# Routing plan folded into the stage before it, and expert tiles described behind each scatter-addition

## The edit

`plan` is no longer a stage. Its counting matmul, its VectorE arithmetic and its padding go to the end of `after`, inside the same block, and the padding is written by plain DMAs of SyncE, whose first row is read into a register. In `experts` the rows' numbers live in four buffers in place of two, tiles 0 and 1 are described ahead, and tile j + 2 is described right after the scatter-addition of tile j is issued, without waiting for any scatter-addition to land. The scatter-additions still follow one another. The cut diff:

```diff
--- before.py
+++ after.py
@@ -171,8 +171,7 @@
             with ExitStack() as late:
                 mod_bc = sb("mod_bc", [P, B, 4, C], ctx=late)
                 after(nc, sb, ps, sem, xf, outf, y_d, wo, wg, w2, w_all, w_in, rows_d, ident, mhalf,
-                      before_me, ones_bf, iota_e, base_e, mod_d, mod_bc, counts, idb, pad)
-            plan(nc, sb, ps, sem, rows_d, ones_bf, counts, pad, base_e, part, iota_t, steps, tri8, plan_e, plan_r)
+                      before_me, ones_bf, iota_e, base_e, mod_d, mod_bc, counts, idb, pad, iota_t, steps, tri8, plan_e, plan_r)
             experts(nc, sb, ps, sem, w1, w_all, w_in, rows_d, gain_d, outf, b2, ident, bias1, norm_g, norm_b,
                     plan_e, plan_r)
 
@@ -887,7 +886,7 @@
 
 
 def after(nc, sb, ps, sem, xf, outf, y_d, wo, wg, w2, w_all, w_in, rows_d, ident, mhalf,
-          before_me, ones_bf, iota_e, base_e, mod_d, mod_bc, counts, idb, pad):
+          before_me, ones_bf, iota_e, base_e, mod_d, mod_bc, counts, idb, pad, iota_t, steps, tri8, plan_e, plan_r):
 
 
     with ExitStack() as mem:
@@ -922,6 +921,24 @@
         prod = sb("c_prod", [P, G, TOP, E], ctx=mem)
         pos = sb("c_pos", [P, G, TOP], ctx=mem)
         posu = sb("c_posu", [P, 2, G * TOP], U32, ctx=mem)
+        cnt = sb("c_cnt", [P, E], ctx=mem)
...
         p_o = [ps(f"c_po{k}", G * C, mem) for k in range(2)]
         p_x = ps("c_px", KC * 512, mem)
         p_r = ps("c_pr", 512, mem)
@@ -954,6 +971,11 @@
         base_done = sem("c_base_done")
         base_out = [sem(f"c_base_out{i}") for i in range(2)]
         sent = [sem(f"c_sent{i}") for i in range(2)]
...
         ALL = TOP * G * DMA
 
         def tokens(g):
@@ -977,6 +999,14 @@
                 for e in range(E):
                     sp.dma_start(w_all[:, e, :].rearrange("p (k c) -> p k c", k=FC),
                                  w2[e].rearrange("(k p) c -> p k c", p=P)).then_inc(w_in, DMA)
+
+                sp.dma_start(rows_d[E * REGION:E * REGION + P, :], pad[:, :]).then_inc(null_out, DMA)
+                sp.wait_ge(pad_done, 1)
+                for e in range(E):
+                    row = sp.value_load(padu[0:1, e:e + 1], min_val=0, max_val=(E - 1) * REGION + N)
+                    sp.dma_start(rows_d[ds(row, P), :], pad[:, :]).then_inc(padded, DMA)
+                sp.wait_ge(null_out, DMA)
+                sp.wait_ge(padded, E * DMA)
 
             @block.gpsimd
             def _(pool):
@@ -1080,6 +1110,8 @@
                         project(g + 1, (3,))
                     scores(g)
                 ranks(GROUPS - 1)
+                pe.wait_ge(counted, 1)
+                pe.matmul(p_r[:, 0:E], ones_bf[:, :], counts[:, :], start=True, stop=True).then_inc(n_done, 1)
 
             @block.scalar
             def _(act):
@@ -1199,7 +1231,10 @@
                 def places(g):
                     k = g % 2
                     dve.wait_ge(rank_done, g + 1)
-                    links.inc(dve.tensor_tensor(counts[:, :], counts[:, :], msum[:, :], ALU.add))
+                    if g < GROUPS - 1:
+                        links.inc(dve.tensor_tensor(counts[:, :], counts[:, :], msum[:, :], ALU.add))
+                    else:
+                        dve.tensor_tensor(counts[:, :], counts[:, :], msum[:, :], ALU.add).then_inc(counted, 1)
                     link(dve.tensor_tensor(rank[:, :, :], p_k[:, 0:G * E].rearrange("p (j e) -> p j e", e=E),
                                            over(base_e, 1, G), ALU.add))
                     link(dve.tensor_tensor(prod[:, :, :, :], one[:, k, :, :, :], over(rank[:, :, :], 2, TOP), ALU.mult))
@@ -1232,87 +1267,31 @@
                 places(GROUPS - 1)
                 start_output(GROUPS - 1)
 
-
-def plan(nc, sb, ps, sem, rows_d, ones_bf, counts, pad, base_e, part, iota_t, steps, tri8, plan_e, plan_r):
-
-
-    with ExitStack() as mem:
-        cnt = sb("d_cnt", [P, E], ctx=mem)
...
-        p_n = ps("d_pn", 512, mem)
...
-        with nc.Block() as block:
-            @block.sync
-            def _(sp):
-                sp.dma_start(rows_d[E * REGION:E * REGION + P, :], pad[:, :]).then_inc(null_out, DMA)
-                sp.wait_ge(null_out, DMA)
-
-            @block.tensor
-            def _(pe):
-                pe.matmul(p_n[:, 0:E], ones_bf[:, :], counts[:, :], start=True, stop=True).then_inc(n_done, 1)
-
-            @block.gpsimd
-            def _(pool):
-                pool.wait_ge(pad_done, 1)
-                for e in range(E):
-                    pool.indirect_dma_start(rows_d[:, :], bass.IndirectOffsetOnAxis(ap=padu[:, e:e + 1], axis=0),
-                                            pad[:, :], None).then_inc(padded, DMA)
-                pool.wait_ge(padded, DMA * E)
-
-            @block.vector
-            def _(dve):
-                links = Tally(chain, 0, 99)
-
-                def link(ins):
-
-                    dve.wait_ge(chain, links.inc(ins))
-
                 dve.wait_ge(n_done, 1)
-                link(dve.tensor_copy(cnt[:, :], p_n[:, 0:E]))
+                link(dve.tensor_copy(cnt[:, :], p_r[:, 0:E]))
                 link(dve.tensor_tensor(pads[:, :], cnt[:, :], base_e, ALU.add))
-                dve.tensor_scalar(padu[:, :], pads[:, :], part, None, ALU.add).then_inc(pad_done, 1)
+                dve.tensor_copy(padu[:, :], pads[:, :]).then_inc(pad_done, 1)
 
                 link(dve.tensor_tensor(more[:, :, :], over(cnt[:, :], 2, 32), over(steps, 1, E), ALU.is_gt))
                 link(dve.reduce_sum(tl[:, :], more[:, :, :], AX_X))
                 link(dve.tensor_tensor(sel[:, :, :], tri8[:, :, :], over(tl[:, :], 1, E), ALU.mult))
-                link(dve.reduce_sum(end[:, :], sel[:, :, :], AX_X))
...
@@ -1329,7 +1308,7 @@
         hT = sb("e_hT", [P, 2, FC, P], ctx=mem)
         ys = sb("e_ys", [P, 2, C], ctx=mem)
         yo = sb("e_yo", [P, 2, C], ctx=mem)
-        name = sb("e_name", [P, 2, 2], I32, ctx=mem)
+        name = sb("e_name", [P, 4, 2], I32, ctx=mem)
         gate = sb("e_gate", [P, 2, 1], ctx=mem)
         gain = sb("e_gain", [P, 2, C], ctx=mem)
         b2_bc = sb("e_b2", [P, E, C], ctx=mem)
@@ -1389,31 +1368,30 @@
 
             @block.gpsimd
             def _(pool):
-                def describe(j, k):
-
-                    pool.wait_ge(x_in[k], DMA * (half(j, k) + 1))
-                    need(pool, y_out, DMA * (j - 1))
-                    pool.tensor_copy(name[:, k, :], xg[:, k, C:C + 2].bitcast(I32)).then_inc(name_done, 1)
+                def describe(j):
+
+                    k = j % 2
+                    pool.wait_ge(x_in[k], DMA * (j // 2 + 1))
+                    need(pool, y_done, j - 1)
+                    pool.tensor_copy(name[:, j % 4, :], xg[:, k, C:C + 2].bitcast(I32)).then_inc(name_done, 1)
                     pool.tensor_copy(gate[:, k, :], xg[:, k, C + 2:C + 3]).then_inc(gate_done, 1)
                     pool.wait_ge(name_done, j + 1)
                     pool.indirect_dma_start(gain[:, k, :], None, gain_d[:, :],
-                                            bass.IndirectOffsetOnAxis(ap=name[:, k, 1:2].bitcast(U32), axis=0)).then_inc(gain_in[k], DMA)
-
-                def add_rows(j, k):
+                                            bass.IndirectOffsetOnAxis(ap=name[:, j % 4, 1:2].bitcast(U32), axis=0)).then_inc(gain_in[k], DMA)
+
+                def add_rows(j):
                     pool.wait_ge(y_done, j + 1)
                     need(pool, y_out, DMA * j)
-                    pool.indirect_dma_start(outf[:, :], bass.IndirectOffsetOnAxis(ap=name[:, k, 0:1].bitcast(U32), axis=0),
-                                            yo[:, k, :], None, bounds_check=N - 1, oob_is_err=False,
+                    pool.indirect_dma_start(outf[:, :], bass.IndirectOffsetOnAxis(ap=name[:, j % 4, 0:1].bitcast(U32), axis=0),
+                                            yo[:, j % 2, :], None, bounds_check=N - 1, oob_is_err=False,
                                             compute_op=ALU.add).then_inc(y_out, DMA)
 
-                describe(0, 0)
-
-                def body(j, k):
-                    describe(j, k)
-                    add_rows(j - 1, 1 - k)
-                for j in range(1, ET):
-                    body(j, j % 2)
-                add_rows(ET - 1, 0)
+                describe(0)
+                describe(1)
+                for j in range(ET):
+                    add_rows(j)
+                    if j + 2 < ET:
+                        describe(j + 2)
                 pool.wait_ge(y_out, DMA * ET)
 
             @block.tensor
```

More of the change, by code:

```diff
@@ L924, in after @@
         posu = sb("c_posu", [P, 2, G * TOP], U32, ctx=mem)
+        cnt = sb("c_cnt", [P, E], ctx=mem)
+        pads = sb("c_pads", [P, E], ctx=mem)
+        padu = sb("c_padu", [P, E], U32, ctx=mem)
+        more = sb("c_more", [P, E, 32], ctx=mem)
+        tl = sb("c_tiles", [P, E], ctx=mem)
+        sel = sb("c_sel", [P, E, E], ctx=mem)
+        ends = sb("c_end", [P, E], ctx=mem)
+        first = sb("c_first", [P, E], ctx=mem)
```

(31 more changed lines are left out.)

## The computation

```python
h = _layernorm(x, axis=-1) * (1 + cb) + sb
scores = h @ Wg
w, idx = top_k(scores, 2); w = softmax(w)
xhat = (h - mean) * rsqrt(var + 1e-6)
normed = xhat[None] * gamma[:, None] + beta[:, None]
hid = relu(einsum('end,edf->enf', normed, W1) + b1[:, None])
out = einsum('enf,efd->end', hid, W2) + b2[:, None] + h[None]
y = einsum('ne,end->nd', cw, out)          # cw: w at the two chosen experts, else 0
x = x + gb * y
```

## Baseline

| | |
|---|---|
| time, median of 3 | 2080.61 us |
| profiled execution: its time / its span | 2089.13 us / 2087.5 us |
| TensorE matmul busy over the span | 1850.1 us (89%) |
| VectorE (DVE) / ScalarE (ACT) / GpSimd (POOL) busy | 1100.0 / 832.7 / 431.4 us |
| chain that ended last, share of scatter-additions' transfers | 22% of the span |
| first and 69th of the 71 scatter-additions issued | 1438.47 us / 2069.20 us |
| experts, 1440 to 1700 us: TensorE busy, granted clock, DMA share | 219.08 of 260 us, 0.99, 0.60 |
| experts, 1800 to 2070 us: the same | 228.33 of 270 us, 0.97, 0.59 |
| attention, 500 to 600 us: the same | 100.00 of 100 us, 1.00, 0.63 |
| W1 of a tile (1 MB): issue to landing, median | 7.4 us |
| last output row block of `after` computed on VectorE | ends 1379.30 us |

### Profiler output for the unedited kernel

The page is one execution under the profiler, slowest core; times in us unless marked ns, Lnnn a source line. Parts: engine busy times, 40 slices in busy tenths (PEclk is TensorE's granted clock), DMA queues, the critical chain, the costliest instruction groups (busy, mean ns, idle before and its releaser), DMA issues. The chain is left out here.

```text
span 2087.5 us, 46346 instructions
## 1 busy us (share of the span) xinstructions
PE 1850.1 (89%) x13484; PEld 1486.5 (71%) x13485; DVE 1100.0 (53%) x3467; ACT 832.7 (40%) x2023; POOL 431.4 (21%) x492
## 2 busy tenths in 40 slices
PE   7979999999999999999999599717888888888887
PEld 3447777777777777777778488616777777777776
DVE  5536666666666676666766358842323233322222
ACT  2346666666666666666666312311111111111110
POOL 1000011010010101101011117662333323323333
PEclk9989999999999999999999799958999999999999
DMA  4675665756657566575665357845656566655564
GB/s 164 253 183 122 154 157 136 169 138 155 154 139 168 134 159 152 141 165 135 162 148 143 100 174 227 287 139 179 161 144 156 151 157 163 157 149 145 157 152 104
DMA packets 239685, 330.56 MB, mean 158 GB/s; under 512 B 24256, under 2 KB 158252, under 8 KB 239504
## 3 DMA queue, kind: packets, MB, share of 16 engines
q1 hardware_dynamic: 212160, 277.96, 49.3%
q0 software_dynamic: 21696, 44.04, 9.3%
q10 hardware_dynamic: 5776, 7.93, 1.1%
HBM read 173.05 MB, written 57.03 MB: 110 GB/s over the span
## 5 line engine op out<-in xcount | busy, mean ns | idle before, releaser
L822 DVE CUSTOM_DVE_ANT_0 a_s<-a_ps,causal 128x640 f32<-128x640 f32 (+7 forms) x512 | 385.5, 753 | 304.0 <-issue 238.0
L776 ACT ACTIVATE a_p<-a_s,a_nmax 128x640 f32<-128x640 f32 (+7 forms) x512 | 398.7, 779 | 58.8 <-DVE a_nmax L822 51.4
L1436 PE MATMUL e_ph<-e_xT,e_w 128*128 128x128 f32 x2272 | 284.3, 286 | 82.1 <-DMA e_w<-in_L_ffn_W_dram 49.5
L701 PE MATMUL a_ps<-a_ka,a_q 128*128 128x512 f32 (+2 forms) x768 | 352.4, 459 | 0.0
L1436 PEld LDWEIGHTS e_ph<-e_xT,e_w 128*128 128x128 f32 x2272 | 273.8, 200 | 106.3 <-issue 103.6
L716 PE MATMUL a_pt<-ident,a_p 128*128 128x128 f32 x2304 | 336.4, 273 | 0.1
L1476 ACT ACTIVATE e_hT<-e_ph,channels 128x128 f32<-128x128 f32 x284 | 81.0, 368 | 613.0 <-PE e_ph L1436 613.0
L730 PE MATMUL a_py<-a_pT,a_v 128*64 128x128 f32 x4608 | 308.1, 278 | 0.9 <-issue 0.9
L789 ACT COPY a_pT<-a_pt 128x512 f32<-128x512 f32 (+3 forms) x448 | 191.3, 457 | 256.8 <-PE a_pt L716 256.8
L716 PEld LDWEIGHTS a_pt<-ident,a_p 128*128 128x128 f32 x2304 | 272.3, 140 | 27.4 <-issue 0.6
L1447 PE MATMUL e_po<-w_all,e_hT 128*128 x1136 | 262.7, 384 | 18.1 <-issue 16.9
(11 more groups left out here) (158 smaller groups left out, 1609.0 us busy)
## 6 DMA issues: line engine op xcount, KB each, us to landing
e_w<-in_L_ffn_W_dram SPq DMA_DIRECT2D x71, 1024.0 KB, 7.4
values<-b_v SPq DMA_DIRECT2D x32, 512.0 KB, 2.9
a_v<-values SPq DMA_DIRECT2D x32, 512.0 KB, 4.2
a_q<-a_high SPq DMA_DIRECT2D x128, 128.0 KB, 3.3
a_q<-a_low SPq DMA_DIRECT2D x128, 128.0 KB, 3.3
a_ka<-a_high SPq DMA_DIRECT2D x128, 128.0 KB, 2.9
a_ka<-a_low SPq DMA_DIRECT2D x128, 128.0 KB, 2.7
a_kb<-a_high SPq DMA_DIRECT2D x128, 128.0 KB, 2.5
```

Of the source, the lines that this page charges most:

```text
L701: mm = pe.matmul(p_s[h][:, at:at + w], q_s[k][:, h, i * P:(i + 1) * P], keys[:, h, at:at + w], start=(part == 0), stop=(part == 1))
L776: act.activation(prob[:, u % 4, 0:w], scor[:, u % 2, 0:w], ACT.Exp, scale=-1.0, bias=nmax[:, k, u:u + 1], accum_out=rsum[:, k, u:u + 1]).t ...
L822: dve.tensor_tensor_reduce(out=scor[:, h, 0:w], in0=p_s[h][:, 0:w], in1=causal[:, T - w:T], scale=-SCALE, scalar=3e38, op0=ALU.add, op1=AL ...
L1436: mm = pe.matmul(p_h[k][:, f * P:(f + 1) * P], w1_t[:, k, c, f * P:(f + 1) * P], xT[:, c, :], start=(c == 0), stop=(c == KC - 1))
```

## A guess before measuring

The prediction took a GpSimd chain to bound the expert stage, with TensorE next; 54 us saved over 69 tiles (0.79 us each) and 14 us from the plan took 2080.6 to 2013 us, range 1996 to 2034 us.

## Timing with the edit

Faster: a run takes 6.9% less time than it did.

The kernel takes 1939.68 us after the change (median of 4 runs, 1937.09 to 1943.05), against 2083.76 us before on the same chip: a ratio of 0.931, with a 95% interval of 0.9278 to 0.9342. That is 144 us less; 68 us had been forecast (from 2080.6 to 2013 us). The profiled execution took 1940.65 us, with a span of 1939.0 us.

A forecast was written before the change was run, and what follows sets the result against it.

The forecast's parts named there:

- what bound the kernel: Expert stage: one GpSimd chain of scatter-addition transfer, copies, gather and issue, not TensorE, takes 9.14 us a tile.
- what would bind it next: Expert stage: with the description out, the GpSimd chain shrinks to about 7.3 us and TensorE ends last.
- W1's transfer would not bind: Expert stage: the weights' transfer takes 7.4 us and has some 12 us, so it should not bind.
- the clock would hold: The clock should hold, since attention keeps 1.00 with TensorE always busy.
- TensorE's pace: Expert stage: 7.85 us a tile of record union plus about 0.5 us of small gaps, taken as 8.35 us.
- the period before: Expert stage before: 9.14 us a tile, from the first scatter-addition at 1438.47 to the 69th at 2069.20.
- the scatter-addition's transfer: Expert stage: 6.90 us of the 9.02 us between two scatter-additions; the chain without the description is about 7.3 us.
- the plan: Between routing and experts: plan and plain pads fit ahead of the last rows' landing, so experts start 13.9 us earlier.
- The strongest way to the other side: Expert stage: contention stretches each scatter-addition to over 9.2 us; with a delayed plan 2085 us; slower by over 0.5%: 0.02.

## Review

### Why the direction was right and the size was not

**The main cause.** In the kernel before, each scatter-addition into the output waited until the one before it had landed, and between that landing and its own issue stood the copies and the gather of a later tile. GpSimd waited for such a landing in each of 68 tiles, 383.0 us in all, and after the first tile its scatter-additions never waited for VectorE's result, so this chain set the pace and rows or weights that arrive earlier could not have helped. With this description moved behind the scatter-addition's issue, it costs the chain nothing. The tile fell from 9.28 us to 7.25 us, which is TensorE's own pace. Putting back only the wait for the landing ahead of the description brought the kernel to 2079.0 us beside 2091.4 us for the kernel before; leaving out only the gather in the kernel before brought it to 1949.9 us; and the new expert stage without the new plan took 1951.3 us.

**Right: what bound the kernel, and what would bind it next.** The prediction read a chain on GpSimd of transfer, copies, gather and issue, and said that TensorE would end last once the description was out of it. The chain of waits after is TensorE alone. It also said that W1's transfer would not bind and that the clock would hold: W1 took 8.4 us at the median and caused no wait in the steady stretch, and the granted clock was 1.00 with TensorE always busy. In the kernel before, TensorE had waited 47.5 us for W1; that too came from the chain, since SyncE asks for rows and W1 only after GpSimd has copied the gate. W1 is close to binding now. It was credited with 12 us; in the kernel after, a load issued at 1770.07 us is for the first product that starts at 1779.67 us, 9.6 us later, and of the loads between 1500 and 1800 us the slowest took 9.2 us.

**Wrong: TensorE's pace, forecast as 8.35 us a tile and measured as 7.25 us.** This is the term that failed, and it is worth 1.10 x 68 = 75 us. It was made of the busy time of the matmul records (7.85 us as a union) and 0.5 us for the small gaps in front of the groups. Neither belongs to TensorE's pace:

- The records of neighbouring groups overlap. The groups of a tile have records of 3.73, 0.38 and 3.62 us when they follow one another, but their starts are 3.57, 0.22 and 3.46 us apart, and those sum to 7.25 us. In the kernel before, most of them stood apart instead, each second product from the transposes and each first product from the second product ahead of it, so that less of the records overlapped. Two more things made the records longer there: in tiles with waits the two products' records are 3.81 and 3.72 us, and the granted clock over the stage was 0.98 (from 1601.2 to 1604.4 us it was 0.50, and the first product that began at 1600.49 us has a record of 5.44 us). The Trainium skill, "Perfetto Trace Analysis", section "Identifying the Most-Contended Engine", says that TensorE's matmul busy share is not a good measure of how close it is to its limit, since its instructions are pipelined and look smaller in the trace. The trace agrees that the busy time misleads, but it errs the other way here: 7.85 us of records stand against a pace of 7.25 us.
- The gaps come with the waiting. The second product cannot start before TensorE's sequencer has read the number of the tile's expert into a register. In the kernel before, this read (TENSOR_LOAD) started at 1779.07 us in one tile, the transposes at 1779.15 us and the second product at 1780.02 us. Of 65 tiles in the middle of that stage, 54 have the second product more than 0.3 us behind the start of the transposes, and in all 54 it starts 0.94 to 1.00 us after the start of this read. In the kernel after, the read starts some 1.6 us before the transposes, and the second product follows the transposes by 0.22 us in all but one of 65 tiles. With only the gather left out of the kernel before, and TensorE's instructions untouched, the gap was above 0.3 us in 7 of 65 tiles, and the tile took 7.24 us where there was none. That the read comes late because the sequencer stood at the wait in front of the first product fits these figures; it was not tried by itself.

The example in the kernel before (lines of the timeline: start us, us, engine; lines of the read: ns min/median/max, first and last start us), and the read in the kernel after, where the transposes of that tile start at 1768.76 us:

```profile
L1442 PEldq TENSOR_LOAD <-plan_e x1: 301/301/301, 1779.1 to 1779.1; - x1
1779.15 0.38 PE L1425 MATMUL e_px<-ident,e_xg 128*128 128x128 f32 x2
1780.02 3.72 PE L1447 MATMUL e_po<-w_all,e_hT 128*128 x16 [0.48 <-issue]
...
L1420 PEldq TENSOR_LOAD <-plan_e x1: 312/312/312, 1767.2 to 1767.2; - x1
```

The right number was in the trace of the kernel before. The first tiles of its expert stage, ahead of the point where the scatter-additions begin to hold TensorE up, start 7.25 and 7.24 us apart. This is TensorE's timeline of that kernel, 1432 to 1452 us (start us, us, engine, line, operation):

```profile
1432.59 0.38 PE L1425 MATMUL e_px<-ident,e_xg 128*128 128x128 f32 x2
1432.81 3.62 PE L1447 MATMUL e_po<-w_all,e_hT 128*128 x16
1436.27 3.73 PE L1436 MATMUL e_ph<-e_xT,e_w 128*128 128x128 f32 x32
1439.84 0.38 PE L1425 MATMUL e_px<-ident,e_xg 128*128 128x128 f32 x2
1440.06 3.62 PE L1447 MATMUL e_po<-w_all,e_hT 128*128 x16
1443.51 3.73 PE L1436 MATMUL e_ph<-e_xT,e_w 128*128 128x128 f32 x32
1447.08 0.38 PE L1425 MATMUL e_px<-ident,e_xg 128*128 128x128 f32 x2
```

**Wrong: the period before, given as 9.14 us and really 9.28 us.** From the first scatter-addition to the 69th there are 68 intervals, and 630.73 us had been divided by 69. That is 0.14 x 68 = 9 us more to gain. With both terms put right the saving of the expert stage is (9.28 - 7.25) x 68 = 138 us, and the two traces show 138.4 us.

**Wrong in size, without effect: the scatter-addition's transfer.** The prediction kept it at about 7.3 us. It fell to 4.6 us, because no gather stands right ahead of it any more. With 7.3 us kept, the chain would have lain just at TensorE's 7.25 us, which would have been a tie by these two figures (an estimate; no run has it). So that TensorE ends last by a clear margin, with GpSimd waiting 4.17 us in each tile, rests on an effect that was not foreseen.

**About right: the plan.** The forecast was 14 us. The stretch from the last scattered row's issue to the experts' first transfer fell from 22.16 to 8.32 us, which is 13.8 us. The folded plan with the old expert stage was 9.2 us faster in time, with an interval of 5 to 11 us; the rest was given back outside that stretch. In its profiled execution 3.4 us of it were in the expert stage, between the first and the 69th scatter-addition, and why stays open.

**The strongest way to the other side did not come.** It was that denser traffic would stretch each scatter-addition to over 9.2 us. The DMA share did rise from 0.60 to 0.76 and 0.78, and W1's median went from 7.4 to 8.4 us, but the scatter-addition became shorter.

### What to carry to other kernels

When a chain is removed and another engine becomes the bound, take that engine's pace from the start-to-start spacing in a stretch where it did not wait, even if this stretch is only the first few tiles; busy records plus the gaps of a waiting engine gave 8.35 us where 7.25 us was true. Where indirect DMAs of one tile must follow one another, issue the other indirect DMAs right behind them and not ahead of them: here, what stood ahead cost its issue and also a part of its own transfer (7.1 us against 4.6 us to the landing).

### What the runs showed of the hardware

A gather that stands 1.3 us ahead of a scatter-addition on GpSimd's queue delays its landing by about 3 us. The scatter-addition landed in 7.1 us with the gather ahead (before), in 7.3 us with it put back there, in 4.6 us with the gather behind it (after), and in 4.1 us without a gather. As the kernel after has as many gathers as the kernel before, it is mostly their place and not their presence that counts. The load of W1 does not explain it: it was issued ahead of the scatter-addition both in the kernel before and without the gather (0.9 and 1.3 us ahead in the tiles at 1778 and 1709 us). The Trainium skill, "DMA: Bandwidth & Descriptors", says that only one software queue is allocated (section "SWDGE vs HWDGE vs iDMA") and that within one queue of one DMA engine descriptors start in order (section "Two DMAs through the same engine are not ordered"). By that rule a scatter-addition starts behind the gather's descriptors, and the 7.3 us against 4.6 us agree with it.

A gather is also dear in DMA time for its size. It moves 128 rows of 1 KB, an eighth of a tile's W1, but without it the software queue's share of the 16 engines fell from 30.2% (after) to 12.1% at the same 7.24 us a tile, and W1 landed in 5.3 us instead of 8.5 us. By difference the gather's share is 18.1% of 7.25 us, or 1.3 us of all 16 engines in each tile; this is an estimate that takes the scatter-additions' own share as unchanged. Whether this comes from many of its rows being the same few rows of DRAM was not tried.

A register read by TensorE's sequencer holds up the next product when it comes late. The product that needs the number starts 0.94 to 1.00 us after the start of the read in the tiles where it is held up, although the read's own record is 0.30 us; a read that starts 1.6 us before the transposes costs nothing. In the kernel before this was 16.9 us of waiting in front of the second products; it cost no time there, since TensorE did not set the pace.
